# A convolution on TensorE: unread products ahead of the first rows, and another order of the split products for half of the tokens

## What was changed

`keep_running(pe, core, bank, n)` issues n products of the identity with itself into a bank that nobody reads at that time. The change puts 34 of them before the first transposes, 2 after each of the first four tiles' transposes and 3 after the halo's. For the first half of the tokens the taps become the outer loop and the channel blocks the inner one, in three banks at once; there the products with the weights' high part (with the tokens' low and high parts) go first, for all taps, and the 36 products with the weights' low part follow. For the second half each unit is done by itself, as before. The number of the convolution's products stays 216.

```diff
         def _(pe):
+            def products(h, m, s, parts, first, last_one):
+                w = slice(m * P, (m + 1) * P)
+                for k in range(dk):
+                    x = ln.columns(k, h * HALF, HALF, TAP[s] - 1)
+                    for n, (a, b) in enumerate(parts):
+                        last = pe.matmul(conv_ps[(h * M3 + m) % 4][:, :].rearrange("p (i t) -> p i t", t=P),
+                                         (conv_hi, conv_lo)[a][:, s, k, w], x[b], start=(first and k == 0 and n == 0),
+                                         stop=(last_one and k == dk - 1 and n == len(parts) - 1))
+                return last
             pe.wait_ge(consts_ready, 2)
+            keep_running(pe, core, conv_ps[0], 34)
             for i in range(4):
                 ln.tensor_turn(pe, i)
+                keep_running(pe, core, conv_ps[0], 2)
             pe.wait_ge(halo_xn_ready, 1)
...
             last.then_inc(halo_turned, 1)
-            turns_before = {(0, 2): 4, (1, 0): 5, (1, 1): 6, (1, 2): 7}
-            for u, (h, m) in enumerate(units):
-                if u >= 4:
-                    pe.wait_ge(qkv_lo_ready, u - 3)
+            keep_running(pe, core, conv_ps[0], 3)
+            turns_before = {(1, 1): 4, (1, 2): 5, (2, 0): 6, (2, 1): 7}
+            pe.wait_ge(ln.lo_ready, 4)
+            for s in range(TAPS):
+                pe.wait_ge(conv_hi_ready, dk * (s + 1))
+                if s == 1:
+                    pe.wait_ge(halo_lo_ready, 1)
+                for m in range(M3):
+                    if (s, m) in turns_before:
+                        ln.tensor_turn(pe, turns_before[s, m])
+                    products(0, m, s, ((0, 1), (0, 0)), s == 0, False)
+            pe.wait_ge(conv_lo_ready, dk * TAPS)
+            for m in range(M3):
                 for s in range(TAPS):
-                    if s == 1:
-                        pe.wait_ge(halo_lo_ready, 1)
-                    if (u, s) in turns_before:
-                        ln.tensor_turn(pe, turns_before[u, s])
-
-                    pe.wait_ge(ln.lo_ready, 4 if h == 0 else tiles)
-                    for k in range(dk):
-                        pe.wait_ge(conv_lo_ready, s * dk + k + 1)
...
+                    last = products(0, m, s, ((1, 0),), False, s == TAPS - 1)
+                last.then_inc(convolved, 1)
+
+            pe.wait_ge(ln.lo_ready, tiles)
+            for m in range(M3):
+                if M3 + m >= 4:
+                    pe.wait_ge(qkv_lo_ready, m)
+                for s in range(TAPS):
+                    last = products(1, m, s, ((1, 0), (0, 1), (0, 0)), s == 0, s == TAPS - 1)
                 last.then_inc(convolved, 1)
             keep_running(pe, core, core.banks[0], 6)
```

More of the change, by code:

```diff
@@ L397, in _ @@
             last.then_inc(halo_turned, 1)
-            turns_before = {(0, 2): 4, (1, 0): 5, (1, 1): 6, (1, 2): 7}
-            for u, (h, m) in enumerate(units):
-                if u >= 4:
-                    pe.wait_ge(qkv_lo_ready, u - 3)
-                for s in range(TAPS):
-                    if s == 1:
-                        pe.wait_ge(halo_lo_ready, 1)
-                    if (u, s) in turns_before:
-                        ln.tensor_turn(pe, turns_before[u, s])
-                    pe.wait_ge(ln.lo_ready, 4 if h == 0 else tiles)
-                    for k in range(dk):
-                        pe.wait_ge(conv_lo_ready, s * dk + k + 1)
[L411 to L415, removed]
+            keep_running(pe, core, conv_ps[0], 3)
[11 more added lines that the diff above has]
+            for m in range(M3):
+                for s in range(TAPS):
+                    last = products(0, m, s, ((1, 0),), False, s == TAPS - 1)
[6 more added lines that the diff above has]
+                    last = products(1, m, s, ((1, 0), (0, 1), (0, 0)), s == 0, s == TAPS - 1)
                 last.then_inc(convolved, 1)
```

## The program it belongs to

```python
x = L0_attn_a_inputs                         # (1, 1024, 512)
x = x + attn_a(_layernorm(x, axis=-1), ...)

def attn_a(inputs, conv_w, conv_b, ...):
    x = lax.conv_general_dilated(inputs, conv_w, window_strides=(1,), padding='SAME',
                                 dimension_numbers=('NWC', 'WIO', 'NWC')) + conv_b
    q, k, v = jnp.split(x, 3, axis=-1)
    ...
```

## The kernel as it stood

| | |
|---|---|
| time, median of 3 runs | 444.12 us (443.34 to 445.33) |
| profiled execution | 445.47 us, span of its slowest core 443.7 us |
| spans of the 8 cores | 438.6 to 443.7 us |
| TensorE (PE) busy | 399.6 us, 90% of the span |
| VectorE (DVE) / ScalarE (ACT) / GpSimd (POOL) busy | 259.9 / 184.1 / 121.0 us |
| convolution's products of 512 columns | 3 x 72, together 88.6 us of busy time |

### Profiler output for the unedited kernel

How to read it: one execution, slowest core, us unless ns; L and a number is a source line. 1 busy time by engine, 2 the same in 40 slices (tenths; PEclk the granted TensorE clock), 3 DMA queues, 4 the chain that set the end, 5 groups by cost and what they waited for, 6 DMA issues and landing times. The chain is left out here.

```text
span 443.7 us, 6276 instructions; the slowest of 8 cores (438.6 to 443.7 us)
## 1 busy us (share of the span) xinstructions
PE 399.6 (90%) x2188; PEld 289.7 (65%) x2188; DVE 259.9 (59%) x738; ACT 184.1 (42%) x501; POOL 121.0 (27%) x110
## 2 busy tenths in 40 slices
PE   0799999989999988787899999999977899999896
PEld 0588777856777766566688788877865555543552
DVE  3856411986667757759751534555782898971240
ACT  0712011058777776734621222332220236778220
POOL 0744601814333332209643000000750021120000
PEclk9999999989999999998999999999996959999999
DMA  7950000930000000005000000000393252000000
GB/s 205 311 175 0 0 1 0 269 124 0 2 2 1 2 1 1 1 1 143 0 0 1 1 1 1 0 1 0 119 106 37 54 98 42 2 1 2 1 1 24
DMA packets 14304, 19.24 MB, mean 43 GB/s; under 512 B 2288, under 2 KB 9008, under 8 KB 14272
## 3 DMA queue, kind: packets, MB, share of 16 engines
q1 hardware_dynamic: 13440, 18.24, 16.6%
q10 hardware_dynamic: 320, 0.56, 0.4%
q0 software_dynamic: 512, 0.03, 0.1%
HBM read 15.91 MB, written 0.79 MB: 38 GB/s over the span
## 5 line engine op out<-in xcount | busy, mean ns | idle before, releaser
L615 ACT ACTIVATE a_prob<-a_prob,a_neg_max 128x128 f32<-128x128 f32 x128 | 49.8, 391 | 35.9 <-DVE a_neg_max L680 35.9
L504 POOL TENSOR_TENSOR a_prob<-a_prob,a_row_inv 128x512 f32<-128x512 f32 x32 | 33.3, 1040 | 65.9 <-DVE a_row_inv L687 65.9
L1526 ACT ACTIVATE g_prob<-g_E 128x512 f32<-128x512 f32 x64 | 35.1, 605 | 21.0 <-PE g_E L1473 20.8
L1175 DVE TENSOR_REDUCE b_neg_part<-g_S 128x1 f32<-128x512 f32 x56 | 36.5, 681 | 5.3 <-PE g_S L1171 5.0
L979 ACT COPY f_h_sb<-f_up 128x512 f32<-128x512 f32 x16 | 9.4, 588 | 53.7 <-PE f_up L28 53.7
L680 DVE CUSTOM_DVE_ANT_0 a_prob<-bank,a_mask 128x128 f32<-128x128 f32 x128 | 29.2, 285 | 4.2 <-PE bank L532 4.2
L26 PE MATMUL c_conv<-c_ln_xT_hi,conv_lo 128*128 128x512 f32 x72 | 30.0, 417 | 0.9 <-DVE c_ln_xT_lo L210 0.9
L27 PE MATMUL c_conv<-c_ln_xT_lo,conv_hi 128*128 128x512 f32 x72 | 29.3, 407 | 0.0
L28 PE MATMUL c_conv<-c_ln_xT_hi,conv_hi 128*128 128x512 f32 x72 | 29.3, 407 | 0.0
L1171 PE MATMUL g_S<-b_k_op,b_q_op 96*128 96x512 f32 x56 | 26.6, 498 | 1.1 <-DVE b_neg_part L1175 0.5
L1473 PE MATMUL g_E<-b_q_op,b_k_op 96*128 96x512 f32 x64 | 26.6, 444 | 0.8 <-ACT g_prob L1526 0.4
(11 more groups left out here) (290 smaller groups left out, 980.5 us busy)
## 6 DMA issues: line engine op xcount, KB each, us to landing
raw<-in_conv_w SPq DMA_DIRECT2D x3, 768.0 KB, 13.3
raw<-in_AT SPq DMA_DIRECT2D x1, 2048.0 KB, 12.6
raw<-in_Bm SPq DMA_DIRECT2D x1, 2048.0 KB, 17.5
x<-in_x SPq DMA_DIRECT2D x6, 256.0 KB, 13.1
gqa_raw<-in_qwT SPq DMA_DIRECT2D x1, 1024.0 KB, 7.3
b_ow<-in_owT SPq DMA_DIRECT2D x1, 1024.0 KB, 5.9
b_q_op<-q_dram SPq DMA_DIRECT2D x4, 256.0 KB, 9.4
b_k_op<-b_kT_hi SPq DMA_DIRECT2D x12, 64.0 KB, 2.3
```

What stands on the lines that cost most here:

```text
L504: pool.tensor_tensor(p, p, bcast(row_inv[:, n, :], P), ALU.mult).then_inc(prob_ready, 1)
L615: last = act.activation(p, p, ACT.Exp, bias=neg_max[:, n, j:j + 1], scale=-1.0, accum_out=row_sum[:, n, j:j + 1])
L1175: return dve.tensor_reduce(b["neg_part"][:, g, j, h:h + 1], bank[:, :], AX_X, ALU.max, negate=True)
L1526: act.activation(prob[:, e % SLOTS, :], E_ps[e % RING][:, :], ACT.Exp, scale=SCALE).then_inc(exp_ready, 1)
```

## A guess before measuring

TensorE was taken to set the pace in the first 75 us. Ten slow products gave 2.1 us and an earlier start 0.4: 444.1 - 2.5 = 441.6, taken as 441.7 us, range 440.4 to 443.7.

## Measured

New time over old: 0.9941, so faster.

The changed kernel takes 441.86 us (median of 5 runs, 441.52 to 442.35) against 444.86 us for the kernel before in the same measurement (443.34 to 445.33). The ratio is 0.9941, 95% interval 0.9922 to 0.9960; it is formed from the single executions and is not the quotient of the two medians. Executions of 462 us and more, in which the cores of one die show a lower granted clock than the others, are left out of every ratio in this document.

A forecast was written before the change was run, and what follows sets the result against it.

The forecast's parts named there:

- an earlier first product: Start of the convolution: a faster fourth turn of transposes lets the products start some 0.4 us sooner.
- Ten slow products go to none: First ten convolution products on TensorE: 0.237 us each instead of 0.443, 2.1 us less, if the clock stays high.
- The clock stays high over the pauses: TensorE between the first transposes: its clock stays at 2.4 GHz over short pauses, the condition for the 2.1 us.
- The 34 unread products hardly delay the first transposes: TensorE before 12.55 us: ten slow and 24 fast products end near 12.5 us at most, more likely 11.
- The new order is only insurance: Convolution: products never waited for the weights' low parts after 18.88 us, so the reordering was given nothing.
- All of it reaches the end: From the convolution to the kernel's end: TensorE has no slack behind it, so the whole 2.5 us reach the end.

## Review

### Why the prediction was right, and where it was not

The forecast was 441.7 us, a gain of 2.5 us: 2.1 from ten products that would no longer run at 1.2 GHz and 0.4 from an earlier first product, nothing from the new order, and all of it reaching the end. The measured time is 441.86 us, ratio 0.9941. The main cause of the gain is the one named: TensorE reaches the convolution at its high clock. With the new order alone and no unread products the kernel stayed at 1.0008 of the time before; with the unread products alone and the old order it went to 0.9974 and, on another chip, 0.9970, a gain of 1.2 to 1.3 us. By its ratio the first measurement gained 2.6 us; the rest of that is not all the change's, as the last step below shows: its granted clock was higher than in the later ones of the same kernel.

**Ten slow products go to none: right.** On the profiled core the first ten products of before took 0.443 us each and the next ten 0.237. After, no core has a slow product. The size was that of one core, though: the eight cores of before had 0, 13, 0, 7, 7, 10, 12 and 6 of them, so the mean gain in the convolution was 1.5 us (56.37 to 54.85 us from its first product to the first of block attention). The Trainium skill, "TensorE: Matmul & The Clock Gate", Part 1, says that the number of matmuls at the low clock varies between runs of the same kernel; by that rule one core's count is no constant, and the traces agree.

**The clock stays high over the pauses: right for all 45 unread products, and only for them.** With the 34 ahead of the transposes alone, the clock fell again on six of eight cores between 15.7 and 17.9 us, after idle stretches of up to 1.1 us between and behind the transposes (granted clock down to 0.72 between 12 and 24 us, 7 to 12 slow products) and the time stayed at 0.9994. With the 11 between and behind the transposes alone, the clock was up in time, but those at 1.2 GHz stood in front of work that others needed, and the first product came at 18.16 us instead of 17.25: 0.9999. Neither part alone shows a gain.

**The 34 unread products hardly delay the first transposes: about right.** They end between 10.8 and 12.2 us. Their last ones hold back cores whose tokens are early: on one core VectorE began its first normalized tile at 10.14 us and the first transpose came 1.84 us later, where it was always 0.69 us before. Faster transposes won that back. The first product came 0.45 us sooner in the mean, against a forecast of 0.4.

**The new order is only insurance: this step failed.** I argued that the products of before never waited for the weights' low parts. That was read on a core whose first ten products were slow, and the slow clock hid the waits. With the high clock and the old order, TensorE waited on 11 of the 16 cores of two profiles for the normalized rows at the first transpose of the second half of the tokens (0.42 to 0.46 us, on two cores 1.38). With that transpose moved 12 products back, it waited for GpSimd's low parts instead. At the full clock the convolution took mostly 55.5 to 55.6 us with the old order, and 54.8 to 54.9 with the new one on every core: the order is worth 0.7 us there. Only one core of the kernel before had neither a slow product nor a wait, and it took 54.91 us.

**All of it reaches the end: this step failed, though the first measurement does not show it.** When the products begin at the high clock, the granted clock often falls soon after, and part of the gain is lost inside the convolution itself. The whole change was profiled three times. With 1.00 on all cores between 24 and 36 us it took 54.85 us for the convolution and the ratio was 0.9941. With six cores at 0.83 to 0.91 it took 55.7 us in the mean and the ratio was 0.9975. With all eight at 0.82 to 0.90 it took 56.1 us and the ratio was 0.9990. Inside one profile the cores left at 1.00 took 54.8 to 54.9 us, those at 0.90 some 0.8 us more and those at 0.83 some 1.7 us more. A granted clock of 0.83 for 12 us is 12 x 0.17 = 2.0 us of lost clock, about the size of the whole gain. The three kernels that still had slow products on most cores (before, the new order alone, the new order with only the 34) had 1.00 there on all 24 cores. Of the seven profiles of kernels that began at the high clock, six had two to eight cores below. The same section of the Trainium skill tells of a peak-current limit that takes a whole die to 13/16 of the clock (0.81) under dense matmuls. In one run here two cores had 0.81 while the other two of their die had 1.00, so the level agrees and the reach does not; by this measurement it can be a pair of cores.

The first measurement was also favoured later on. Between 70 and 100 us all eight cores of its profile had a granted clock of 1.00, and the block attention up to its last product into `a_O` took 113.6 us; in the other nine profiles, the kernel before and the whole change twice among them, the clock there was 0.91 to 0.96 and the same stretch took 114.3 to 115.1 us on each of the 72 cores. This was no matter of the profiled execution alone: the granted clock, as a mean over the cores and the whole execution, was 0.973 to 0.976 in all five executions of the first measurement and 0.961 to 0.970 in the 21 that count of the same kernel's two later measurements. Against the first profile the two later ones of the whole change lost 0.8 and 1.3 us in the convolution and 1.2 us each in the block attention, 2.0 and 2.5 us together, and over the timed executions their cores' mean span was 2.0 and 2.2 us longer (440.5 and 440.7 against 438.6 us). So the higher clock accounts for the first measurement's lead over the later ones, and some 1.2 us of what it gained over the kernel before belong to the clock of the block attention and not to the code.

So the forecast lies close to the first measurement partly by luck: the order gave more than forecast, the mean of the slow products was smaller than on the core read, and the chip did not lower the clock in the convolution or in the block attention. The plain mean of the three ratios is 0.9969, a gain of 1.4 us; the two later ones alone give 0.9983, a gain of 0.8 us, a third of the 2.5 us forecast. On one chip, in one comparison, the whole change came to 0.9990 and the unread products with the old order to 0.9970; their intervals overlap, so whether the denser order costs more by the lower clock than its 0.7 us is open. Open too is why the lower clock comes in some executions and not in others, since no run varied what leads to it (that it goes with products that begin at the high clock is seen in ten profiles and not shown to be its cause), and what gave that first measurement its higher clock, 1.00 between 70 and 100 us where each of the other nine profiles had a mean of 0.92 to 0.93.

### What to carry to other kernels

When TensorE idles while the first data come, unread products can raise its clock before the first real one; here they had to begin before the first rows came, and some had to stand in every pause until dense work started. Look at all cores before pricing slow products or claiming that nothing waits: a slow engine hides the waits behind it, and they appear once it is fast. Repeat such a change on more than one chip, because the granted clock can take back at 24 us what was won at 17. Compare a stretch whose code did not change as well: where it became shorter, as the block attention did here by 1.2 us, the measurement had something that the change did not bring.

### What the runs showed of the hardware

- The granted clock column read 1.00 while products were 0.43 us apart at the start of the kernel, and 0.72 to 0.86 when the clock had been high and fell. Only the distance between products tells the first case.
- The clock rose at a different time on each core: in the kernel before, two cores had no slow product at 17.2 us, and another had them until 23.9 us.
- A lowered granted clock came in pairs of cores between 24 and 36 us (cores 0 and 1 at 0.83, cores 2 and 3 at 1.00 in the same execution), and the products were then 0.26 us apart instead of 0.237.
- In nine of ten profiles the granted clock was lowered again between 70 and 100 us, to 0.91 to 0.96 on every core; the one without it passed the block attention in 113.6 us instead of 114.3 to 115.1.
